# Attention and expert network in one kernel: work in full array mode between narrow matmuls is done in arrays of 128 rows by 32 columns

## The chip, the cores and the metric

The kernel runs on all 8 cores of one Trainium2 chip. Each core has its own TensorE (matrix products, PE in the profile, with its weight loads shown as PEld), VectorE (DVE), ScalarE (ACT), GpSimd (POOL), a SyncE queue (SP) that issues DMAs, an SBUF of 128 partitions and a PSUM of 8 banks. The metric is the device time of the slowest core, in microseconds (us). The kernel before takes 72.65 us, the median of three runs (72.46 to 72.83).

## The reference

```python
x = L0_attn_x                                   # (2, 1024, 128)
xn = _layernorm(x, axis=-1)
# attention: 16 heads of 8, masked where j > i
qkv = xn @ in_proj_w.T + in_proj_b
scores = jnp.einsum('bqhd,bkhd->bhqk', q, k) * d ** (-0.5)
attn = jax.nn.softmax(jnp.where(mask, -jnp.inf, scores), axis=-1)
s = jnp.einsum('bhqk,bkhd->bqhd', attn, v).reshape(b, s, e) @ out_proj_w.T + out_proj_b
# mixture of 8 experts (128 -> 256 -> 128), the two best of each token
probs = jax.nn.softmax(xf @ Wr, axis=-1)
k_vals, k_ids = lax.top_k(probs, 2)
combine = zeros.at[arange(T)[:, None], k_ids].add(k_vals / sum(k_vals))
for wg, wu, wd, ce in experts:
    h = jax.nn.relu(xf @ wg) * (xf @ wu)
    acc = acc + ce[:, None] * (h @ wd)
x = x + s * _silu(acc)
```

## The kernel before

Each core computes 256 tokens (`TOK`), every fourth of one of the two sequences, and reads all 1024 positions of that sequence for its keys and values. It normalises x, turns it, projects keys, queries and values, and then works on two things at once: the attention of its tokens and the expert network of its tokens.

**Attention** goes in four groups `g` of four heads. Keys and queries are cut into bf16 terms and laid out so that a score is a product over 64 rows. Per group there are five units "a" (`score_a`, L883): raw scores with the queries on the partitions, of which DVE takes the maximum ("top", L721). The maxima are cut into three bf16 parts (`split_max`, L690), turned by TensorE (`turn_max`, L910) and added to the query rows by DVE ("place", L742). Then come five units "b" (`score_b`, L918): scores with the keys on the partitions, with the maximum taken off by the product itself. ACT takes their exponentials ("exp", L503), and TensorE weighs the values with them ("pv", `weigh`, L948). Units are numbered through the groups: a 0 to 19, b 0 to 19, pv 0 to 19. Score units share pairs of PSUM banks: the next unit in a pair waits until ACT or DVE has read the one before it (`pair_wait`, L870).

**Experts**: 16 steps `up` (L822) give gate and up products, ACT copies them out (L495, L496), and POOL multiplies them into `hid` (L426). The router's combine weights are turned (`turn_combine`) and spread over the partitions in four steps `wide` of two experts (L843), ACT copies them to `wide_combine` (L487), and POOL scales `hid` by them, one instruction of 128x512 for each expert (L432). Four steps `down` (L857) of two experts each multiply by the down weights and are summed into `z_t` by DVE ("sum", L733 and L736).

**Array modes.** TensorE works in three shapes here. The scores are 64 rows by 64 columns, four products side by side in one array. The weighing has a stationary operand of 128 rows by 18 columns for each of four heads, written to PSUM partitions 0, 32, 64 and 96: arrays of 128 rows by 32 columns, four side by side. All else has 128 rows by 128 columns. A product of float32 operands stands in the trace as two MATMULs with two weight loads; one of bf16 as one of each.

**Order.** There is no dynamic scheduling. The table `AT` gives each step a due time in us, `schedule()` sorts the steps by it into `ORDER`, and each engine walks `ORDER` and issues its own part of each step, so the order on every engine is fixed and each engine works strictly in that order. The steps `turn_max`, `turn_raw`, `combine`, `wide` and `down` share one PSUM bank (`TURN_BANK`): each waits until the step before it in that bank has been read (`turn_bank_wait`, L325).

Of the kernel before, what the change touches and what calls it, by code (L numbers as in the profile page):

```python
# [20 lines left out]
ALU = mybir.AluOpType  # L21
# [3 lines left out]
P = 128  # L25
# [6 lines left out]
TOK = BLOCKS * OWN  # L32
TILES = TOK // P
G = 4
# [3 lines left out]
FC = DFF // P  # L38
# [8 lines left out]
SLOT = P // G  # L47
# [12 lines left out]
PV_BANK, TURN_BANK, WARM_BANK = 6, 7, 5  # L60
# [5 lines left out]
CHUNK = 2  # L66
# [84 lines left out]
for n, what in enumerate(UNITS):  # L151
    free = FIRST_PAIRS if ORDER.index(what) < UPS_LAST + 4 else FIRST_PAIRS + (GU_PAIR,)
    PAIR_OF[what] = min(free, key=lambda pair: max([i for i in range(n) if PAIR_OF[UNITS[i]] == pair], default=-1))
TURNS = [w for w in ORDER if w[0] in ("turn_max", "turn_raw")]

TURN_USES = [w for w in ORDER if w[0] in ("turn_max", "turn_raw", "combine", "wide", "down")]
# [3 lines left out]
def build(nc, x, front, more, w_gate_up, w_down, end, out):  # L160
    ctx = ExitStack()
    with ctx:
# [230 lines left out]
        def _(pool):  # L393
# [28 lines left out]
            for what in ORDER:  # L422
                if what[0] == "hid":
                    s = what[1]
                    pool.wait_ge(up_copied, s + 1)
                    nc.gpsimd.tensor_tensor(hid[:, s // FC, s % FC, :], gate[:, s % GATES, :], up_sb[:, s % GATES, :],  # L426
                                            ALU.mult).then_inc(hid_ready, 1)
                elif what[0] == "scale":
                    e = what[1]
                    pool.wait_ge(hid_ready, (e + 1) * FC)  # L430
                    pool.wait_ge(wide_copied, e // 2 + 1)
                    nc.gpsimd.tensor_tensor(hid[:, e, :, :], hid[:, e, :, :],  # L432
                                            wide_combine[:, e, :].unsqueeze(1).to_broadcast([P, FC, TOK]), ALU.mult)\
                      .then_inc(scaled, 1)
            pool.wait_ge(gated_ready, 1)
            nc.gpsimd.tensor_tensor(o_t[:, 0:P], gated[:, 0:P], x_bias[:, 0:P], ALU.add).then_inc(o_ready[0], 1)  # L436

# [348 lines left out]
        def _(pe):  # L786
# [56 lines left out]
            def wide_combines(what):  # L843

                j = what[1]
                if j == 0:
                    pe.wait_ge(pick_ready, 2)
                    pe.wait_ge(combine_t_ready, 1)
                turn_bank_wait(pe, what)
                for i in range(2):  # L850
                    e = 2 * j + i
                    last = nc.tensor.matmul(ps[:, TURN_BANK, i * TOK:(i + 1) * TOK],  # L852
                                            pick[:, e:e + 1].to_broadcast([P, P]), combine_t[:, :],
                                            start=True, stop=True)
                last.then_inc(wide_done, 1)

            def down(what):  # L857

                c = what[1]
                experts = range(c * CHUNK, (c + 1) * CHUNK)  # L860
                pe.wait_ge(scaled, (c + 1) * CHUNK)
                pe.wait_ge(down_loaded[c * CHUNK // 4], 16)
                turn_bank_wait(pe, what)
                for e in experts:
                    for f in range(FC):
                        last = nc.tensor.matmul(turn_bank, w_d[:, e, f, :], hid[:, e, f, :],  # L866
                                                start=(e == experts[0] and f == 0), stop=(e == experts[-1] and f == FC - 1))
                last.then_inc(down_done, 1)

            def pair_wait(what):  # L870
# [39 lines left out]
            def turn_max(what):  # L910
                g = what[1]
                pe.wait_ge(m_split, g + 1)
                turn_bank_wait(pe, what)
                for q in range(4):
                    last = nc.tensor.transpose(max_turned[:, q * P:(q + 1) * P], m_parts[:, g % 2, q, :], ident_h[:, :])  # L915
                last.then_inc(turned, 1)

            def score_b(what):  # L918
# [151 lines left out]
```

## Time and profile before

| | |
|---|---|
| median of 3 runs | 72.65 us (72.46 to 72.83) |
| the profiled execution's own time | 72.43 us |
| its span, slowest core (core 7) | 70.6 us |
| spans of the eight cores | 70.2 to 70.6 us |
| PE busy | 63.5 us, 1050 MATMULs |
| DVE, ACT, POOL busy | 49.1, 40.1, 31.6 us |
| down products (L866) | 32 MATMULs, 7.9 us |
| turned maxima (L915) | 16 MATMULs, 1.6 us |
| spread combine weights (L852) | 8 MATMULs, 1.6 us |
| weighing (L961) | 256 MATMULs |

The span is from the first to the last instruction of a core. A row of a timeline gives start, busy time, engine, line, operation, operands and the number of instructions merged into it. MATMULs overlap, and a MATMUL's duration reaches well past the start of the next; what one costs is read from the distance of the starts, not from its duration. The granted clock of TensorE was 1.00 on core 7 over the whole span.

### The profile page before, as it was taken

The page shows a single profiled execution, that of the slowest core. Times are in us where ns is not written, and L with a number is a line of the kernel's source. Part 1 is how long each engine was busy: PE and PEld are TensorE (multiplying, and loading weights), DVE is VectorE, ACT ScalarE, POOL GpSimd, SP SyncE. Part 2 cuts the span into 40 slices and gives each one's busy share as a digit, 9 for nine tenths or more (in the row PEclk, how much of TensorE's full clock was granted, in tenths as well). Part 3 has the DMA queues.
Part 4 walks back from the last instruction along what each step waited for, and adds up shares of the span by engine and source line. Part 5 has one row for each costly group of instructions (what it writes and reads, how often), then busy time and mean ns, then how long its engine had stood idle before and what let it go on. Part 6 is the DMA issues. An engine that isn't in the chain of part 4 may idle for free.

```text
span 70.6 us, 2498 instructions; the slowest of 8 cores (70.2 to 70.6 us)
## 1 busy us (share of the span) xinstructions
PE 63.5 (90%) x1050; PEld 45.8 (65%) x1050; DVE 49.1 (69%) x139; ACT 40.1 (57%) x79; POOL 31.6 (45%) x45
## 2 busy tenths in 40 slices
PE   0999489998999999999999999999999999999800
PEld 0999365995858556686467666476777677867500
DVE  1057882889939999996494899898999400795440
ACT  5201575963973435768962686974042999693300
POOL 5999603460894740199966995760000000000020
PEclk9999999999999999999999999999999999999999
DMA  0698899308689999998870000000000000000001
GB/s 0 212 216 255 261 318 311 146 1 149 124 156 99 190 221 225 215 241 194 191 184 21 9 0 9 0 0 9 0 0 9 0 0 9 0 9 0 0 27 47
DMA packets 3610, 7.17 MB, mean 101 GB/s; under 512 B 400, under 2 KB 1680, under 8 KB 3600
## 3 DMA queue, kind: packets, MB, share of 16 engines
q1 hardware_dynamic: 3600, 7.02, 40.7%
q8 instruction: 8, 0.13, 0.7%
q14 instruction: 2, 0.02, 0.1%
HBM read 4.27 MB, written 0.13 MB: 62 GB/s over the span
## 4 chain that ended last, share of the span: by engine, by line
PE 65%; DVE 19%; DMA 5%; ACT 5%; issue 2%; ACTq 0%
PE ps L961 13%; PE ps L832 13%; PE ps L866 11%; PE ps L899 8%; PE ps L933 7%; DMA x_sb<-x 5%; DVE mx L721 5%; DVE bn L539 2%; PE ps L905 2%; DVE k_rest L566 2%; DVE terms L572 2%; PE ps L852 2%; PE ps L915 2%; ACT terms L466 2%; PE ps L806 2%
## 5 line engine op out<-in xcount | busy, mean ns | idle before, releaser
L721 DVE TENSOR_REDUCE mx<-ps 128x2 f32<-128x1024 f32 (+1 forms) x20 | 24.0, 1220 | 3.3 <-PE ps L905 2.3
L503 ACT ACTIVATE probs<-ps 128x1024 f32<-128x1024 f32 (+2 forms) x20 | 17.8, 938 | 8.9 <-PE ps L944 8.6
L832 PE MATMUL ps<-xn_t,w_gu 128*128 128x256 f32 x64 | 16.0, 388 | 0.4 <-ACT up_sb L496 0.4
L426 POOL TENSOR_TENSOR hid<-gate,up_sb 128x256 f32<-128x256 f32 x16 | 11.3, 727 | 5.6 <-ACT up_sb L496 5.4
L832 PEld LDWEIGHTS ps<-xn_t,w_gu 128*128 128x128 f32 x64 | 11.4, 190 | 2.8 <-ACT up_sb L496 0.8
L432 POOL TENSOR_TENSOR hid<-hid,wide_combine 128x512 f32<-128x512 f32 x8 | 10.0, 1275 | 5.0 <-ACT wide_combine L487 5.0
L961 PE MATMUL ps<-probs,v_all 128*18 128x256 f32 (+7 forms) x256 | 10.2, 288 | 0.0
L436 POOL TENSOR_TENSOR o_t<-gated,x_bias 128x128 f32<-128x128 f32 x1 | 0.5, 453 | 20.2 <-DVE gated L781 20.2
L495 ACT ACTIVATE gate<-ps 128x256 f32<-128x256 f32 x16 | 6.1, 383 | 5.4 <-PE ps L832 5.3
L789 PE MATMUL ps<-ident_h 128*128 128x128 bf16 x84 | 7.2, 264 | 1.8 <-POOL ident_h L398 1.7
L899 PE MATMUL ps<-rows 64*64 64x512 bf16 (+1 forms) x96 | 8.2, 354 | 0.1
L789 PEld LDWEIGHTS ps<-ident_h 128*128 128x128 bf16 x84 | 6.8, 123 | 2.0 <-POOL ident_h L398 1.7
L866 PE MATMUL ps<-hid,w_d 128*128 128x256 f32 x32 | 7.9, 391 | 0.0
L961 PEld LDWEIGHTS ps<-probs,v_all 128*18 128x18 f32 x256 | 5.4, 97 | 3.4 <-issue 1.0
L933 PE MATMUL ps<-rows 64*64 64x256 bf16 (+7 forms) x256 | 6.8, 226 | 0.0
L866 PEld LDWEIGHTS ps<-hid,w_d 128*128 128x128 f32 x32 | 5.7, 189 | 1.6 <-issue 0.9
L933 PEld LDWEIGHTS ps<-rows 64*64 64x64 bf16 x256 | 4.6, 107 | 2.4 <-issue 1.3
L496 ACT ACTIVATE up_sb<-ps 128x256 f32<-128x256 f32 x16 | 6.1, 384 | 0.0
L899 PEld LDWEIGHTS ps<-rows 64*64 64x64 bf16 x96 | 2.7, 105 | 3.8 <-issue 2.0
L944 PE MATMUL ps<-ident_h,masks_h 64*64 64x64 bf16 x128 | 4.4, 191 | 0.0
L905 PE MATMUL ps<-masks_h,ident_h 64*64 64x256 bf16 x64 | 4.2, 269 | 0.0
L736 DVE TENSOR_TENSOR z_t<-ps,z_t 128x256 f32<-128x256 f32 x3 | 1.3, 419 | 3.7 <-PE ps L866 3.7
(117 smaller groups left out, 75.0 us busy)
## 6 DMA issues: line engine op xcount, KB each, us to landing
w_gu<-w_gate_up SPq DMA_DIRECT2D x4, 512.0 KB, 9.2
rows<-terms SPq DMA_DIRECT2D x6, 320.0 KB, 6.8
w_d<-w_down SPq DMA_DIRECT2D x2, 512.0 KB, 8.5
x_sb<-x SPq DMA_DIRECT2D x2, 256.0 KB, 3.7
rows<-terms SPq DMA_DIRECT2D x4, 128.0 KB, 3.1
more_sb<-more SPq DMA_DIRECT2D x1, 260.0 KB, 6.0
end_sb<-end SPq DMA_DIRECT2D x1, 192.5 KB, 7.2
front_sb<-front SPq DMA_DIRECT2D x1, 129.0 KB, 3.6
```

Of the source, the lines that this page charges most:

```text
L426: nc.gpsimd.tensor_tensor(hid[:, s // FC, s % FC, :], gate[:, s % GATES, :], up_sb[:, s % GATES, :], ALU.mult).then_inc(hid_ready, 1)
L432: nc.gpsimd.tensor_tensor(hid[:, e, :, :], hid[:, e, :, :], wide_combine[:, e, :].unsqueeze(1).to_broadcast([P, FC, TOK]), ALU.mult)\
L495: nc.scalar.activation(gate[:, s % GATES, :], ps[:, UP_BANKS[s], 0:TOK], ACT.Relu)
L496: nc.scalar.activation(up_sb[:, s % GATES, :], ps[:, UP_BANKS[s], TOK:2 * TOK], ACT.Copy)\
L503: nc.scalar.activation(probs[:, n % PROBS, :, 0:B_COLS[u]], ps[:, pair:pair + 2, 0:B_COLS[u]], ACT.Exp, scale=SCALE).then_inc(exp_done, 1)
L721: nc.vector.tensor_reduce(found, scores, X, ALU.max).then_inc(a_used, 1)
L789: nc.tensor.matmul(ps[:, WARM_BANK, 0:P], ident_h[:, :], ident_h[:, :], start=True, stop=True)
L832: last = nc.tensor.matmul(ps[:, UP_BANKS[s], i * TOK:(i + 1) * TOK], w_gu[:, e, i, c * P:(c + 1) * P], own_t, start=True, stop=True)
L866: last = nc.tensor.matmul(turn_bank, w_d[:, e, f, :], hid[:, e, f, :], start=(e == experts[0] and f == 0), stop=(e == experts[-1] and f == ...
L899: last = nc.tensor.matmul(ps[c * HALF:(c + 1) * HALF, PAIR_OF[what] + r, at:at + keys], rows[pair_rows(r), g * G // 2 + c, own], rows[pair ...
L933: nc.tensor.matmul(ps[side * HALF:(side + 1) * HALF, pair + r, at:at + w], of[:, keys:keys + HALF], of[:, S + kb * OWN:], start=(i == 0 an ...
L961: last = nc.tensor.matmul(ps[h * SLOT:h * SLOT + VW, PV_BANK, kb * OWN:TOK], v_all[:, kb, g * G + h, 0:VW], probs[:, n % PROBS, h % 2, at: ...
```

## The change

Three kinds of step are written either as before or as four products of 32 columns that stand side by side: `turn_max`, `wide` and `down` (the tuple `EITHER`). The new function `columns_of` looks, for such a step, at the nearest TensorE step before and after it in `ORDER` that is not itself of these kinds. If at least one of the two is a `pv` and neither is a step in full array mode (the tuple `WHOLE`), the step is done in four column slices; otherwise as before. Twelve steps are of these kinds; six of them are sliced: `turn_max` 1, 2 and 3, `wide` 3, `down` 2 and `down` 3. A slice takes 32 columns of the stationary operand and the whole moving operand, and writes 32 partitions of the result.

The order of the steps is unchanged. POOL's scaling of an expert is two instructions of 128x256 where it was one of 128x512, for all eight experts, and `down` waits for twice the count.

```diff
+EITHER = ("turn_max", "wide", "down")
+WHOLE = ("turn", "keys", "values", "up", "combine", "turn_raw")
+ON_TENSOR = [w for w in ORDER if w[0] in EITHER + WHOLE + ("a", "b", "pv")]
+def columns_of(what):
+    n = ON_TENSOR.index(what)
+    sides = [next((w[0] for w in side if w[0] not in EITHER), None) for side in (ON_TENSOR[n::-1], ON_TENSOR[n:])]
+    if "pv" in sides and not any(kind in WHOLE for kind in sides):
+        return [slice(m * SLOT, (m + 1) * SLOT) for m in range(G)]
+    return [slice(0, P)]
...
-                    nc.gpsimd.tensor_tensor(hid[:, e, :, :], hid[:, e, :, :],
-                                            wide_combine[:, e, :].unsqueeze(1).to_broadcast([P, FC, TOK]), ALU.mult)\
-                      .then_inc(scaled, 1)
+                    for f in range(FC):
+                        nc.gpsimd.tensor_tensor(hid[:, e, f, :], hid[:, e, f, :], wide_combine[:, e, :], ALU.mult)\
+                          .then_inc(scaled, 1)
...
-                    last = nc.tensor.matmul(ps[:, TURN_BANK, i * TOK:(i + 1) * TOK],
-                                            pick[:, e:e + 1].to_broadcast([P, P]), combine_t[:, :],
-                                            start=True, stop=True)
+                    for at in columns_of(what):
+                        last = nc.tensor.matmul(ps[at, TURN_BANK, i * TOK:(i + 1) * TOK],
+                                                pick[:, e:e + 1].to_broadcast([P, at.stop - at.start]), combine_t[:, :],
+                                                start=True, stop=True)
...
-                pe.wait_ge(scaled, (c + 1) * CHUNK)
+                pe.wait_ge(scaled, (c + 1) * CHUNK * FC)
...
-                        last = nc.tensor.matmul(turn_bank, w_d[:, e, f, :], hid[:, e, f, :],
-                                                start=(e == experts[0] and f == 0), stop=(e == experts[-1] and f == FC - 1))
+                        for at in columns_of(what):
+                            last = nc.tensor.matmul(turn_bank[at, :], w_d[:, e, f, at], hid[:, e, f, :],
+                                                    start=(e == experts[0] and f == 0),
+                                                    stop=(e == experts[-1] and f == FC - 1))
...
-                    last = nc.tensor.transpose(max_turned[:, q * P:(q + 1) * P], m_parts[:, g % 2, q, :], ident_h[:, :])
+                    for at in columns_of(what):
+                        last = nc.tensor.transpose(max_turned[at, q * P:(q + 1) * P], m_parts[:, g % 2, q, at], ident_h[:, :])
```

What stands in TensorE's queue around `down` 2, before the change (`w_d` are the down weights, `v_all` the values, `rows` the score operands):

```order
L944 MATMUL ps<-ident_h,masks_h 64x2x32 x4
L961 MATMUL ps<-probs,v_all 18x128 x4
L961 MATMUL ps<-probs,v_all 18x96 x4
L866 MATMUL ps<-hid,w_d 128x256 x4
L933 MATMUL ps<-rows 64x224 x8
```

and after it:

```order
L963 MATMUL ps<-ident_h,masks_h 64x2x32 x4
L980 MATMUL ps<-probs,v_all 18x128 x4
L980 MATMUL ps<-probs,v_all 18x96 x4
L883 MATMUL ps<-hid,w_d 32x256 x16
L952 MATMUL ps<-rows 64x224 x8
```

The place is the same; four products of 128 columns became sixteen of 32 columns (each is two MATMULs in the trace, being float32), in the shape of the weighing ahead of them. The turning of the third group's maxima, between scores and weighing, in TensorE's queue before the change (`m_parts` are the cut maxima):

```order
L933 MATMUL ps<-rows 64x96 x8
L944 MATMUL ps<-ident_h,masks_h 64x2x32 x8
L915 MATMUL ps<-ident_h,m_parts 128x128 x4
L961 MATMUL ps<-probs,v_all 18x192 x4
L961 MATMUL ps<-probs,v_all 18x160 x4
```

and after it:

```order
L952 MATMUL ps<-rows 64x96 x8
L963 MATMUL ps<-ident_h,masks_h 64x2x32 x8
L934 MATMUL ps<-ident_h,m_parts 32x128 x16
L980 MATMUL ps<-probs,v_all 18x192 x4
L980 MATMUL ps<-probs,v_all 18x160 x4
```

Here too nothing moved in place: four transposes became sixteen, now in the shape of the weighing behind them.

## Rows read from the trace of the kernel before

**Rows 1.** The page: its first line, and the shares of the chain.

```profile
span 70.6 us, 2498 instructions; the slowest of 8 cores (70.2 to 70.6 us)
PE 65%; DVE 19%; DMA 5%; ACT 5%; issue 2%; ACTq 0%
```

**Rows 2.** PE timeline of core 7, start and busy in us: down 2 with its neighbours.

```profile
51.98 0.58 PE L961 MATMUL ps<-probs,v_all 128*18 128x128 f32 x16
52.48 1.99 PE L866 MATMUL ps<-hid,w_d 128*128 128x256 f32 x8
54.41 0.39 PE L933 MATMUL ps<-rows 64*64 64x224 bf16 x8
```

**Rows 3.** PE timeline, narrow windows: first, second and last MATMUL of down 2.

```profile
52.48 0.48 PE L866 MATMUL ps<-hid,w_d 128*128 128x256 f32 x1
...
52.80 0.59 PE L866 MATMUL ps<-hid,w_d 128*128 128x256 f32 x2
...
54.10 0.38 PE L866 MATMUL ps<-hid,w_d 128*128 128x256 f32 x1
```

**Rows 4.** PE timeline: down 3 and the weighing behind it.

```profile
57.86 1.99 PE L866 MATMUL ps<-hid,w_d 128*128 128x256 f32 x8
59.78 1.02 PE L961 MATMUL ps<-probs,v_all 128*18 128x160 f32 x40
```

**Rows 5.** PE timeline, narrow windows: two rounds of pv 5, the first of pv 6.

```profile
44.98 0.41 PE L961 MATMUL ps<-probs,v_all 128*18 128x256 f32 x4
...
45.21 0.40 PE L961 MATMUL ps<-probs,v_all 128*18 128x256 f32 x4
...
45.54 0.39 PE L961 MATMUL ps<-probs,v_all 128*18 128x224 f32 x4
```

**Rows 6.** PE timeline: wide 3 and the weighing behind it.

```profile
43.26 0.39 PE L852 MATMUL ps<-combine_t,pick 128*128 128x256 bf16 x2
43.59 0.58 PE L961 MATMUL ps<-probs,v_all 128*18 128x128 f32 x16
```

**Rows 7.** PE timeline: turn_max 2 and the weighing behind it.

```profile
47.14 0.40 PE L915 MATMUL ps<-ident_h,m_parts 128*128 128x128 bf16 x4
47.47 0.96 PE L961 MATMUL ps<-probs,v_all 128*18 128x192 f32 x32
```

**Rows 8.** PE timeline: turn_max 1, then the units a 11 and a 12.

```profile
40.18 0.40 PE L915 MATMUL ps<-ident_h,m_parts 128*128 128x128 bf16 x4
40.52 0.41 PE L899 MATMUL ps<-rows 64*64 64x512 bf16 x4
...
41.22 0.41 PE L899 MATMUL ps<-rows 64*64 64x512 bf16 x4
```

**Rows 9.** DVE timeline: the maximum of a 10, and the third sum.

```profile
39.24 1.22 DVE L721 TENSOR_REDUCE mx<-ps 128x2 f32<-128x1024 f32 x1
...
54.69 0.42 DVE L736 TENSOR_TENSOR z_t<-ps,z_t 128x256 f32<-128x256 f32 x1
```

**Rows 10.** ACT timeline, narrow windows: the exponentials of b 3, b 6 and b 12.

```profile
40.14 1.02 ACT L503 ACTIVATE probs<-ps 128x1024 f32<-128x1024 f32 x1
...
44.57 0.92 ACT L503 ACTIVATE probs<-ps 128x896 f32<-128x896 f32 x1
...
55.69 0.81 ACT L503 ACTIVATE probs<-ps 128x768 f32<-128x768 f32 x1
```

**Rows 11.** The chain of waits, start and length in us: twelve narrow mask products.

```profile
46.49 0.11 PE ps L944 x12
```

**Rows 12.** Groups by line (busy us, mean ns, idle before): the weighing's weight loads.

```profile
L961 PEld LDWEIGHTS ps<-probs,v_all 128*18 128x18 f32 x256 | 5.4, 97 | 3.4 <-issue 1.0 <-ACT probs L503 0.9
```

**Rows 13.** POOL timeline: two products, the last two scalings; ACT timeline: a gate copy.

```profile
31.06 1.41 POOL L426 TENSOR_TENSOR hid<-gate,up_sb 128x256 f32<-128x256 f32 x2
...
44.60 2.50 POOL L432 TENSOR_TENSOR hid<-hid,wide_combine 128x512 f32<-128x512 f32 x2 [1.31 <-ACT wide_combine L487]
...
32.04 0.38 ACT L495 ACTIVATE gate<-ps 128x256 f32<-128x256 f32 x1 [0.20 <-PE ps L832]
```

## The prediction

> **What bounds the kernel now.** I read the page first: the chain of what ended last lies 65% on PE [rows 1]. The chain in order of time stays on PE through the whole stretch that the change touches. So I went to PE's timeline there, and asked of each place that the change touches how far the next start lies behind what the matmuls stream. Durations don't tell that, since a MATMUL's duration covers the start of the next. The stream of one float32 MATMUL over 256 columns is read inside down 2: six starts lie between 52.80 and 54.10, so 0.216 us each [rows 3]. Others go by columns: 0.108 for 256 columns of bf16 (one pass instead of two), 0.054 for 128.
>
> Against that, down 2 shows three pieces in which nothing streams. Ahead of it: the weighing begins at 51.98 and streams two rounds of 128 and two of 96 columns, 0.38 us, but down 2 begins 0.50 us later [rows 2]; 0.12 is lost in going from arrays of 128 by 32 to 128 by 128. At its first MATMUL: the second start comes 0.32 after the first [rows 3], 0.10 more than the stream, since the 128-column float32 weight load of the second is not hidden yet. Behind it: the scores start 0.31 after the last start [rows 2, 3], so 0.09 for going to 64 by 64. The change aims at such pieces.
>
> **What each place gives.** Four narrow products side by side should take the time of one wide one: the weighing does exactly that, a round of four float32 products over 256 columns starts 0.23 us before the next [rows 5] (0.01 over the stream, its first fill), with 18 columns each instead of 32. So the streaming stays: eight rounds of 0.216 in a down, four of 0.054 in a turning, two of 0.108 in wide 3. What changes is at the edges.
>
> - down 2: the 0.12 ahead goes (the weighing has the same shape), the 0.10 of the first load goes (narrow loads go under the weighing's last rounds), and leaving costs 0.12 (leaving the narrow shape, as above) instead of 0.09, and 0.01 for a fill is not due. 0.31 becomes 0.12: 0.19 to 0.20 saved; I take 0.20.
> - down 3: scores stand ahead, weighing behind. It takes 57.86 to 59.78, 1.92 us [rows 4], of which eight streams are 1.73. The rest, 0.10 of first load and 0.09 of leaving, goes but for a fill of 0.01: 0.18.
> - wide 3: 43.26 to 43.59, 0.33 [rows 6], against 0.216 of stream: 0.11 at most, 0.09 after a fill and the rounding.
> - turn_max 2: 47.14 to 47.47, 0.33 [rows 7], against 0.216: 0.11, less 0.03 for a fill and the four narrow starts of the last round: 0.08. turn_max 3 has the same neighbours: 0.08.
> - turn_max 1: the entry of 0.12 goes, the exit becomes 0.12 from 0.09 to 0.11 (0.34 between the starts [rows 8], 0.216 of stream): about 0.11.
>
> Together 0.74 us less of PE. Not all of it reaches the end, because PE meets waits which today hide in the overlap of the durations.
>
> - turn_max 1 gives nothing. a 11 behind it starts at 40.52 [rows 8]; it needs the bank pair that DVE's maximum of a 10 reads until 39.24 + 1.22 = 40.46 [rows 9], and a semaphore takes some 0.05. That maximum started behind DVE's copy of down 0's sum, which the change leaves alone. And a 12 at 41.22 [rows 8] waits for the exponentials of b 3, until 40.14 + 1.02 = 41.16 [rows 10]. Both are where they were.
> - wide 3 gives 0.09. pv 6 starts at 45.54 although its stream was free at 45.43 [rows 5]: it waits for exp 6, 44.57 + 0.92 = 45.49 [rows 10]. But exp 6 itself waits for b 6, which PE does right behind wide 3, so it moves along.
> - turn_max 2 gives 0.08 and down 2 0.20: behind them each unit's bank is free in time.
> - turn_max 3 gives nothing. It needs the bank of the third sum, which DVE, busy with maxima, reads from 54.69 to 55.11 [rows 9] and reads only 0.17 earlier after the change; and pv 12 behind it starts with exp 12, 55.69 + 0.81 = 56.50 [rows 10], 0.09 later than PE would be ready. ACT's exponentials from 11 on start with b 11, behind down 2 and ahead of turn_max 3, so they carry only what was gained until then.
> - down 3 gives 0.18: exp 17 to 19, on which the last weighing waits, start when PE has scored b 17, behind down 3.
>
> Sum: 0.09 + 0.08 + 0.20 + 0.18 = 0.55 us.
>
> **The scaling in halves.** Two experts take 2.50 us, 1.25 each [rows 13]. A half is bounded below by half of that, 0.63, and above by the whole, 1.25; the nearest row is the product of 256 columns, two in 1.41 us, 0.70 apart [rows 13], so an expert costs 1.40 and POOL does 0.15 us more for each, 1.2 us in all. The last two scalings end at 47.1 [rows 13] and down 3 asks for them at 57.86 [rows 4]: a cover of 10 us. The narrow place is early: the ninth and tenth product of hid start at 31.06 behind the first scaling [rows 13], and ACT's copy at 32.04 overwrites a buffer that waits for the first of them, done near 31.8. It moves by 0.15, to 31.9: nothing. It would bind from 0.25 us more, a half of 0.75; beyond that the copy, and the first exponentials behind it on ACT, come later by the rest, 0.25 us at a half of 0.88.
>
> The profiled execution took 72.43 us around its span of 70.6 [rows 1]; that less 0.55 is 71.88. The median of the runs is 0.22 above that execution, so the forecast is 72.65 - 0.55 = **72.10 us**.
>
> **A rule that speaks against it.** Twelve narrow mask products, each with a weight load of its own, take 0.11 us of the chain [rows 11], 9 ns each; so by this trace sixteen narrow transposes fit into 0.216 us. The Trainium skill ("TensorE: Matmul & The Clock Gate", "Wait — 56ns, not 53.3ns?") says that starts never come closer than about 25 ns; by that a turning of sixteen would be 0.40 us instead of 0.22. The trace disagrees where products stand side by side.
>
> **Rivals.**
>
> *The narrow loads are not hidden in the short rounds.* A load of the weighing takes 97 ns [rows 12]. Were a round of the turning no shorter than a load, it would be 0.10 instead of 0.054, 0.18 more for each turning; wide 3 and the downs have rounds of 0.108 and 0.216 and don't care. turn_max 1 would end 0.07 later and a 12's wait would swallow it; turn_max 2 would lose 0.10 instead of gaining 0.08; turn_max 3's loss lies in pv 12's wait. 0.55 - 0.18 = 0.37: **72.28 us**. For it: the loads are 32 columns wide and not the 18 of any row. Against it: the 9 ns above, with loads of 64 columns. The Trainium skill ("TensorEngine Tiling (Array Packing)", "Restrictions") says that column tiling switches the fast weight load off, which would work in this direction; no row here shows a 32-column load.
>
> *The first load of a down stays exposed.* A down waits for three semaphores, and its first load might not go ahead of the weighing's end. Then 0.10 stays in down 2 and in down 3: 0.35, **72.30 us**. For it: no row has a down behind a weighing in one shape. Against it: all three were met long before.
>
> *All of it arrives.* If the waits move along, 0.74: **71.91 us**. Against it, a 11 and a 12 above.
>
> *Slower: the four slices are not done side by side.* All four stream the same operand (`hid` in down), where the four heads of the weighing have different ones. If they queued, each down would be eight rounds of 4 x 0.216 instead of 0.216, 5.2 us more, and with down 2 and 3 the kernel would take 72.65 + 10.4 = **83 us**; it decides from 0.55 / 16 = 0.034 us more in each of the sixteen rounds, where the gain is gone. Against it: the mask products (L940 to L945) stream one operand into both column halves, and four of them together take what [rows 11] shows.
>
> **How the numbers follow.** Less than 0.5% (0.36 us) either way is what a measurement of this kernel can hardly tell from no change. The forecast has 0.62, its own range 71.95 to 72.25; hidden loads failing 0.15; the exposed first load 0.09; all of it 0.07; queueing, in part at least, 0.04; POOL's halves at over 0.75 us or another new wait 0.03, some tenths slower or level. Faster by over 0.5% is the forecast and the full gain, nearly whole, and a part of the two at 72.3: 0.67. Within: 0.27. Slower: 0.06. The range for 8 in 10 goes from 71.80, which takes in the full gain, to 72.45, which takes in both at 72.3.
>
> **What would show it.** In the changed kernel's trace: down 2 begins 0.38 to 0.40 us after the weighing ahead of it instead of 0.50, and its rounds are 0.216 apart; down 3 to the weighing 1.74 us instead of 1.92; turn_max 2 to pv 7 0.25 instead of 0.33; a 11 and a 12 still at 40.52 and 41.22; pv 12 waiting for exp 12, some 0.1 longer or more; 1140 MATMULs; POOL's halves at about 0.70. Rounds of a turning at 0.10, a second start in down 2 at 0.32, or rounds of a down over 0.22 would each make a step wrong, and so would scores of a 11 that start earlier. If the time is below 71.9 the waits were not fixed; above 72.4 something is late that I hold to be covered.

## The result and the profile after

The changed kernel takes 71.69 us, the median of six runs, and the kernel before, timed beside it, 72.53 us (72.36 to 72.83). The ratio is 0.9861, with an interval of 0.9826 to 0.9897. One of the six runs of the changed kernel (78.89 us) was disturbed and is left out of the ratio; the others lie between 71.48 and 71.98. In a later comparison the ratio was 0.9849 [0.9819, 0.9879]. So the change gives 0.8 to 1.1 us. The forecast was 72.10 us with a range down to 71.80: the direction was right, the gain was larger than forecast by more than the range allowed.

The page of the changed kernel; [rows 1] are its counterparts:

```profile
span 70.0 us, 2686 instructions; the slowest of 8 cores (69.3 to 70.0 us)
...
q8 instruction: 9, 0.15, 0.9%
q14 instruction: 3, 0.02, 0.2%
...
PE 62%; DVE 20%; DMA 6%; ACT 5%; issue 2%; SPq 1%; ACTq 0%
```

q8 and q14 are queues that bring instructions (packets, MB, share of 16 engines' span). On the page of the kernel before they are

```profile
q8 instruction: 8, 0.13, 0.7%
q14 instruction: 2, 0.02, 0.1%
```

The slowest core gained only 0.6 us, but the quickest 0.9 (70.2 to 69.3). The profiled core differs between the two, so spans compare badly here. Every core's time can be cut into pieces at events that both kernels have: the start until the end of exponential 3; the *stretch* from there to the end of exponential 19, the last, in which all sliced steps lie; the *tail* from there to the end of DVE's last addition; and the end, with the last transfer and the barrier of the engines. Of the changed kernel (core 0), ACT's timeline (start and busy time in us) bounds the stretch:

```profile
39.56 1.73 ACT L518 ACTIVATE probs<-ps 128x768 f32<-128x768 f32 x2 [1.88 <-PE ps L963]
...
61.45 1.83 ACT L518 ACTIVATE probs<-ps 128x1024 f32<-128x1024 f32 x2
```

and the last line of the chain of waits (start and length) ends the tail:

```profile
67.17 0.34 DVE o_t L798
```

Exponential 3 ends at 41.29, exponential 19 at 63.28, the addition at 67.51: a stretch of 21.99 and a tail of 4.23 us. Before the change (core 7), exponential 3 ends at 41.16 [rows 10], and the last exponentials are

```profile
61.88 1.83 ACT L503 ACTIVATE probs<-ps 128x1024 f32<-128x1024 f32 x2
```

with the end of the chain at

```profile
67.61 0.34 DVE o_t L783
```

so the stretch was 63.71 - 41.16 = 22.55 and the tail 4.24. Read in the same way, the stretch is 22.54 to 22.55 on each of the eight cores before and 21.98 to 22.01 after. **The stretch gave 0.56 us, where 0.55 was forecast.** The first piece varies from core to core in both kernels (40.77 to 41.29 us) and is untouched.

The rest of the gain lies behind the last addition. SyncE's waits, the last two rows (waited for: us in total, times, longest), before the change:

```profile
SPq L162 <- DMA out<-o_t: 1.2, 1, 1.2
...
SPq L162 <- PEq L162: 0.5, 1, 0.5
```

and after it:

```profile
SPq L177 <- DMA out<-o_t: 1.4, 1, 1.4
...
SPq L177 <- PEq L177: 0.2, 1, 0.2
```

The first row is the output's transfer, 1.2 to 1.4 us on the cores of both kernels. The second is the barrier at the end of the program, in which every engine reports: 0.5 us on all eight cores before, 0.2 on all eight after. Between GpSimd's last two events there, the trace has 0.434 to 0.442 us before and 0.083 to 0.084 after; this *end gap* is 0.35 us shorter. The core whose first piece is the same in both kernels (core 6, 40.78 and 40.77) goes from 70.26 to 69.30: 0.56 + 0.35 + 0.04 from the transfer and less than 0.01 elsewhere.

### The steps in TensorE's timeline

Core 0 of the changed kernel runs 0.12 to 0.13 us late against core 7 of the kernel before, as the first piece says. Start and busy time, changed kernel:

```profile
40.65 0.41 PE L917 MATMUL ps<-rows 64*64 64x512 bf16 x4
...
41.34 0.41 PE L917 MATMUL ps<-rows 64*64 64x512 bf16 x4
...
43.38 0.40 PE L868 MATMUL ps<-combine_t,pick 128*32 128x256 bf16 x8
43.61 0.39 PE L980 MATMUL ps<-probs,v_all 128*18 128x128 f32 x8
...
47.14 0.41 PE L934 MATMUL ps<-ident_h,m_parts 128*32 128x128 bf16 x16
47.38 0.34 PE L980 MATMUL ps<-probs,v_all 128*18 128x192 f32 x4
...
51.92 0.58 PE L980 MATMUL ps<-probs,v_all 128*18 128x128 f32 x16
52.32 1.91 PE L883 MATMUL ps<-hid,w_d 128*32 128x256 f32 x32
54.16 0.39 PE L952 MATMUL ps<-rows 64*64 64x224 bf16 x8
...
55.20 0.41 PE L934 MATMUL ps<-ident_h,m_parts 128*32 128x128 bf16 x16
...
57.60 1.93 PE L883 MATMUL ps<-hid,w_d 128*32 128x256 f32 x32
59.36 0.71 PE L980 MATMUL ps<-probs,v_all 128*18 128x160 f32 x25
```

The distances of the starts, against [rows 2, 4, 6, 7]:

| piece | before | after | gain | forecast |
|---|---|---|---|---|
| wide 3 to the weighing | 0.33 | 0.23 | 0.10 | 0.09 |
| turn_max 2 to the weighing | 0.33 | 0.24 | 0.09 | 0.08 |
| weighing, down 2, to the scores | 2.43 | 2.24 | 0.19 | 0.20 |
| down 3 to the weighing | 1.92 | 1.76 | 0.16 | 0.18 |

The four add up to 0.54 with the rounding of two decimals. The first two rows are a 11 and a 12. Less the 0.12 of the cores they stand at 40.53 and 41.22: where they were [rows 8], though turn_max 1 is now sliced. turn_max 3 starts at 55.20, which on the other core's clock is 0.23 before its old 55.31, although 0.38 had been gained by then; it stands 0.15 behind the end of the third sum (55.05 here). And down 3 begins at 57.60 - 0.12 = 57.48, 0.38 before its old 57.86, which is what the first three rows of the table gave: turn_max 3 added nothing.

### The profile page after: what moved, and what is told of

Same layout as the page of the kernel before. It is cut to its first block, busy times and chain, and to the rows that moved or that the text cites. A ratio compares the mean times of both kernels' runs of the same rounds, so it can differ in the third digit from the quotient of the medians.

```text
span 70.0 us, 2686 instructions; the slowest of 8 cores (69.3 to 70.0 us)
## 1 busy us (share of the span) xinstructions
PE 62.1 (89%) x1140; PEld 44.4 (63%) x1140; DVE 49.2 (70%) x139; ACT 40.0 (57%) x79; POOL 32.7 (47%) x53
## 3 DMA queue, kind: packets, MB, share of 16 engines
HBM read 4.27 MB, written 0.13 MB: 63 GB/s over the span
## 4 chain that ended last, share of the span: by engine, by line
PE 62%; DVE 20%; DMA 6%; ACT 5%; issue 2%; SPq 1%; ACTq 0%
PE ps L847 13%; PE ps L980 12%; PE ps L883 11%; PE ps L917 8%; DVE mx L736 7%; PE ps L952 7%; DMA x_sb<-x 6%; PE ps L923 2%; DVE k_rest L581 2%; DVE terms L587 2%; PE ps L868 2%; ACT terms L481 2%; PE ps L821 2%; PE ps L934 1%; PE ps L963 1%
## 5 line engine op out<-in xcount | busy, mean ns | idle before, releaser
L448 POOL TENSOR_TENSOR hid<-hid,wide_combine 128x256 f32<-128x256 f32 x16 | 11.1, 728 | 4.7 <-ACT wide_combine L502 4.7
L804 PE MATMUL ps<-ident_h 128*128 128x128 bf16 x84 | 6.5, 248 | 1.8 <-POOL ident_h L413 1.7
L883 PE MATMUL ps<-hid,w_d 128*32 128x256 f32 (+1 forms) x80 | 7.8, 382 | 0.0
L804 PEld LDWEIGHTS ps<-ident_h 128*128 128x128 bf16 x84 | 6.1, 114 | 2.0 <-POOL ident_h L413 1.7
L883 PEld LDWEIGHTS ps<-hid,w_d 128*32 128x32 f32 (+1 forms) x80 | 4.8, 126 | 2.1 <-issue 0.7
L554 DVE BATCH_NORM_STATS2 bn<-x_sb 128x6 f32<-128x128 f32 x8 | 1.7, 280 | 3.1 <-DMA x_sb<-x 3.1
```

The source lines that it names most:

```text
L448: nc.gpsimd.tensor_tensor(hid[:, e, f, :], hid[:, e, f, :], wide_combine[:, e, :], ALU.mult)\
L804: nc.tensor.matmul(ps[:, WARM_BANK, 0:P], ident_h[:, :], ident_h[:, :], start=True, stop=True)
L883: last = nc.tensor.matmul(turn_bank[at, :], w_d[:, e, f, at], hid[:, e, f, :], start=(e == experts[0] and f == 0), stop=(e == experts[-1] ...
```

## The experiments

Three things had to be told apart: where the 0.56 comes from, what shortened the barrier, and a third, which came up on the way, a gap in TensorE's queue. The table has what each core's trace gave, with the pieces as above; the ratio is to the kernel before, on the same chip. "Single run" means that there is one time and so no ratio. Four rows (turn_max 1, 3 only; four sliced; down 1 too; slice by slice) come from a comparison on another chip, in which the kernel before took 73.27 us and the changed kernel was not timed; their ratios can't be set beside the changed kernel's, their stretches can.

| kernel | stretch us | tail us | end gap us | ratio |
|---|---|---|---|---|
| before | 22.54 to 22.55 | 4.23 to 4.24 | 0.44 | |
| changed | 21.98 to 22.01 | 4.23 to 4.24, one core 4.61 | 0.08 | 0.9861 [0.9826, 0.9897] |
| changed, again | 21.98 to 22.04 | 4.23 to 4.27 | 0.08 | 0.9849 [0.9819, 0.9879] |
| changed, scaling whole | 21.98 to 21.99 | 4.23, three cores 4.34 to 4.79 | 0.42 | 0.9944 [0.9908, 0.9979] |
| before, halves | 22.54 to 22.55 | 4.23 to 4.24 | 0.08 | 0.9948 [0.9919, 0.9976] |
| before, 8 memsets | 22.54 to 22.55 | 4.23 to 4.24 | 0.08 | 0.9958 [0.9924, 0.9992] |
| before, 2 memsets | 22.54 to 22.55 | 4.24 | 0.08 | single run |
| down 2, 3 only | 22.18, one core 22.24 | 4.23 to 4.24 | 0.08 | 0.9932 [0.9897, 0.9966] |
| turn_max 1, 3 only | 22.54 to 22.55 | 4.23 to 4.24 | 0.08 | single run |
| four sliced | 22.00 to 22.01 | 4.23 to 4.52 | 0.08 | 0.9936 [0.9895, 0.9977] |
| down 1 too | 21.92 to 21.97 | 4.23 to 4.57 | 0.08 | 0.9916 [0.9876, 0.9956] |
| slice by slice | 27.30 to 27.31 | 4.23 to 4.24 | 0.08 | single run |
| four sliced, 54 warming | 22.00 to 22.06 | 4.23 | 0.08 | 1.0016 [0.9988, 1.0044] |
| five sliced, 30 warming | 21.94 to 22.37 | 4.23 to 4.24 | 0.08 | 1.0110 [1.0073, 1.0147] |

### The two parts of the change, apart

The changed kernel with the scaling whole again:

```diff
-                    for f in range(FC):
-                        nc.gpsimd.tensor_tensor(hid[:, e, f, :], hid[:, e, f, :], wide_combine[:, e, :], ALU.mult)\
-                          .then_inc(scaled, 1)
+                    nc.gpsimd.tensor_tensor(hid[:, e, :, :], hid[:, e, :, :],
+                                            wide_combine[:, e, :].unsqueeze(1).to_broadcast([P, FC, TOK]), ALU.mult)\
+                      .then_inc(scaled, 1)
...
-                pe.wait_ge(scaled, (c + 1) * CHUNK * FC)
+                pe.wait_ge(scaled, (c + 1) * CHUNK)
```

> The changed kernel with POOL's scaling whole again (one instruction of 128x512 an expert), all six slicings kept. Two parts of the gain are told apart: the stretch from the end of exp 3 to the end of exp 19 on ACT (22.55 us before, 21.98 changed), and the end, where SP waits for PE's queue after the last store has landed (0.5 us before, 0.2 changed). Theory A (the slices shorten the stretch, POOL's eight further instructions shorten the end): stretch 21.98, wait at the end back at 0.5, time 0.57 us below the kernel before, 0.35 above the changed one. Rival B (the slices, that is PE's longer program, shorten the end too): stretch 21.98, wait at the end 0.2, time as the changed kernel. Rival C (the end differs from run to run by chance): wait at the end mixed over the cores.

Measured: the whole gain of the stretch stays, and the barrier's wait is back at 0.5 us on all eight cores (end gap 0.42), in the last row of SyncE's waits:

```profile
SPq L177 <- PEq L177: 0.5, 1, 0.5
```

The time misses the expectation: a ratio of 0.9944 is 0.41 us below the kernel before, where 0.57 was expected. Three cores have tails of 4.34 to 4.79 us in this run, and the slowest core sets the time; that this is the missing part fits, but was not tested.

The reverse is the kernel before with the same halves and nothing sliced.

> The kernel before with POOL's scaling in halves and nothing else. Theory A: stretch from exp 3 to exp 19 unchanged at 22.55, wait of SP for PE's queue at the end 0.2 instead of 0.5, time 0.35 us below the kernel before. Rival B (PE's program length does it): end 0.5 and time unchanged. Rival D (the halves shorten something in the middle): stretch below 22.55.

Measured: ratio 0.9948, which is 0.38 us; the stretch unchanged, the end gap 0.08 us on all cores. In the traces the two parts of the change are independent: the slices give 0.56 in the stretch, the halves 0.35 at the end.

### Is it the halves, or the number of GpSimd instructions?

Nothing in the barrier works on `hid`. But the page shows one more packet on the instruction queue q14 of the changed kernel, and GpSimd issues eight instructions more. (Over the pages of all runs, q14 has two packets in the kernel before and in the changed kernel with the scaling whole, and three in all others. So it goes with GpSimd's program, and q8, with nine packets in the five kernels of 1140 and more MATMULs and eight in the others, with TensorE's.) So the kernel before got eight one-column memsets into a spare tile, behind its scalings, and later only two:

```diff
+            for i in range(8):
+                nc.gpsimd.memset(spare[:, i:i + 1], 0.0)
```

> The kernel before, scaling whole, with eight memsets of one column on POOL behind the last scaling, in its 20 us of idle time. They do nothing that is used. Theory A in its sharper form (only the number of POOL's instructions matters, by where its instruction fetch falls): POOL's late fetch moves from the end of the program to the middle, the wait at the end is 0.2 instead of 0.5, time 0.35 us below the kernel before, stretch 22.55. Rival E (the size of the halved instructions, not their number, matters): end 0.5 and no change.

> The kernel before with two additional one-column memsets on GpSimd, where the run with eight of them had an end barrier gap of 0.08 us and the kernel before 0.43. Theory E (the 8 KB fetch of instructions stands at a fixed number of instructions, and the kernel before ends just behind that number): either two suffice and the gap is 0.08 us with the stretch still 22.55, or the gap stays at 0.43 and the border lies between two and eight. Rival: the gap shrinks in proportion to the instructions added, to about 0.34 us.

Measured: both have the end gap of 0.08 us with the stretch of 22.55. The eight have a ratio of 0.9958, which is 0.31 us, and the two a single run of 71.88 us, where the kernel before took 72.61. Two tiny instructions do what the eight halves do, so it is neither the work nor in proportion to the number. Where the packet goes is seen in the stretches of core 7, kernel before (us, busy time of each engine with its instructions, granted clock, DMA share, GB/s):

```profile
45.00:47.00 2.00, 2.00 (x89) 1.14 (x84) 1.90 (x7) 1.52 (x3) 2.00 (x2) 1.00 0.00 0
...
70.50:73.00 2.50, 0.00 (x0) 0.00 (x0) 0.00 (x0) 0.00 (x0) 0.00 (x0) 0.62 0.01 3
```

and with the two memsets:

```profile
45.00:47.00 2.00, 2.00 (x88) 1.32 (x80) 1.90 (x8) 1.53 (x3) 1.85 (x4) 1.00 0.02 4
...
70.50:73.00 2.50, 0.00 (x0) 0.00 (x0) 0.00 (x0) 0.00 (x0) 0.00 (x0) 0.70 0.00 0
```

4 GB/s over 2 us are 8 KB, one packet of q14. With the two memsets it starts at 45.48 us, ahead of the memsets themselves (46.70), and the changed kernel, too, has it at 45 to 46 us. In the kernel before it is the last thing in the trace, 3 GB/s over 2.5 us: it starts at 71.23 us on this core, after the span has ended at 70.6, which is why the page counts two packets. On all eight cores it starts about 0.7 us behind GpSimd's last event (70.53 here). So the barrier did not wait for this packet to arrive. The Trainium skill ("Runtime: NRT & Kernel Launch", "Instruction fetch mechanics") says that each engine's sequencer streams its program in blocks over a DMA queue of its own, and that crossing a block is mostly hidden. These traces agree with the first half, with packets of 16 KB on q8 and of 8 KB on q14; where a packet is fetched at the very end, the gap was 0.35 us longer. What is shown is that the number of GpSimd's instructions decides, and that the place of the packet and the gap change together. Why the gap is longer stays open: asking for the packet could cost it, its arrival could not, and no run separates the asking from other things that change with the count.

### Which slices carry the 0.56

Only down 2 and 3 sliced; then only turn_max 1 and 3; then the four on which the forecast counted. All three keep the halves:

```diff
+SLICED = (("down", 2), ("down", 3))
...
 def columns_of(what):
+    if what not in SLICED:
+        return [slice(0, P)]
```

> The changed kernel with only down 2 and down 3 in slices; the three turnings and wide 3 at full width, POOL's halves kept. By the prediction's sum the downs carry 0.20 + 0.18 of the stretch: 22.55 - 0.38 = 22.17 us, and against the changed kernel 0.19 us more (21.98 there). If the turnings and wide 3 gave nothing on the path: 21.98. If their slices carried more than their 0.17: above 22.2. The end as in the changed kernel, 0.2.

> The changed kernel with only turn_max 1 and turn_max 3 in slices; wide 3, turn_max 2 and both downs at full width, POOL's halves kept. The prediction has both give PE about 0.1 us each and the end nothing, since a 11 waits for the maximum of a 10, a 12 for exp 3 and pv 12 for exp 12: stretch from exp 3 to exp 19 22.55, as before. If they reach the end: 22.35 to 22.45. Tail from exp 19 to the last addition 4.23 on all cores.

> The changed kernel without the slicing of turn_max 1 and turn_max 3 (wide 3, turn_max 2, down 2, down 3 stay sliced, POOL's halves kept). Two questions. Do the two turnings give nothing: then the stretch is 21.98 to 22.00, as changed; else up to 22.1. And does the length of PE's program matter: in the changed kernel and in e1 some cores (1 of 8 and 3 of 8) show PE without instructions for 0.3 to 0.5 us in the last weighings, always at the same instruction. Theory F (that instruction is the first of a block of PE's program that is fetched late; 24 MATMULs and their loads fewer move it behind the last weighing, where the block has long come): tail from exp 19 to the last addition 4.23 on all 8 cores, time 0.0 to 0.3 below the changed kernel. Rival G (disturbance of single executions): tails of 4.3 and more on some cores here too.

Measured: the downs alone give 22.55 - 22.18 = 0.37 (forecast 0.38), the two turnings alone nothing (22.55), the four 0.54, which leaves 0.02 for the two turnings beside them. With only the downs sliced, wide 3 costs what it did in [rows 6] (core 6):

```profile
43.23 0.39 PE L873 MATMUL ps<-combine_t,pick 128*128 128x256 bf16 x2
43.55 0.58 PE L985 MATMUL ps<-probs,v_all 128*18 128x128 f32 x16
```

The changed kernel with down 1 sliced as well, which stands between scores:

```diff
-    if "pv" in sides and not any(kind in WHOLE for kind in sides):
+    if ("pv" in sides or what == ("down", 1)) and not any(kind in WHOLE for kind in sides):
```

> The changed kernel with down 1 in slices too, which stands between two a units, so both changes of shape stay: from 64 by 64 to 128 by 32 and back instead of 128 by 128. Theory (exposed first load of 0.10 goes, leaving costs 0.02 more): stretch 21.98 - 0.09 = 21.90. Rival: the bank of b 11 or DVE's maxima hold it, 21.98. Theory F on the program's length: 24 MATMULs more put the late block earlier into the last weighings, so more cores show the gap there, in the stretch's last exponentials or in the tail; then its time is not below the changed kernel's. Rival G: gaps as rare as in the changed kernel.

Measured: the stretch is 21.92 to 21.97, 0.06 shorter than the changed kernel's on most cores, where 0.09 was expected. Three of the eight cores have a long tail (4.30 to 4.57), where the changed kernel had one. Whether the total is better is not known, as the changed kernel was not timed beside it.

### Side by side only for neighbours in the queue

The changed kernel with the loops of a sliced `down` turned, so that each slice does its eight products in a row:

```diff
-                for e in experts:
-                    for f in range(FC):
-                        for at in columns_of(what):
+                for at in columns_of(what):
+                    for e in experts:
+                        for f in range(FC):
```

> The changed kernel with the loops of down turned round: all products of one column slice, then of the next, so that neighbours in the queue use the same 32 columns. It measures what the sliced downs rest on. If only neighbours in the queue run side by side: each of down 2 and down 3 takes four times its 1.73 us, 6.9 us, and the stretch grows by some 10 us, less what waits give back. If products of other slices are let past: near 21.98.

Measured: 77.22 us, and a stretch of 27.30, 5.3 longer, about half of what was expected for full queueing. The same 32 MATMULs of down 2, on core 7:

```profile
52.59 4.57 PE L883 MATMUL ps<-hid,w_d 128*32 128x256 f32 x32
57.09 0.29 PE L952 MATMUL ps<-rows 64*64 64x224 bf16 x4
```

4.50 us to the scores instead of 1.84. One after the other, 32 streams of 0.216 would be 6.9 us, so some products of different slices still overlap, but the fourfold overlap is gone. This is the prediction's rival of queueing slices, in part: the order of the loops inside `down` is what keeps it away.

### A gap at a fixed place of TensorE's queue

In the run with the scaling whole, core 2 had a tail of 4.79 instead of 4.23. Its chain of waits:

```profile
61.91 0.95 PE ps L980 x34
62.86 0.51 issue
63.37 0.63 PE ps L980 x15
```

TensorE stands for half a microsecond in the middle of the last weighing and waits for nothing that the trace has. The changed kernel's core 3 has the same, 0.32 us. Theory F, above, took it for a fixed place in TensorE's program and expected it to do no harm once it lies behind the last weighing. The run with four slicings, which has 24 MATMULs less, missed that: six of its eight cores have tails of 4.36 to 4.52, and the gap (0.26 us in the chain of core 4) stands behind the weighing, in another line. But counted from the front it is the same place. MATMULs up to the gap and from there on, changed kernel, core 3 (the columns are the stretch, busy time with the count, clock, DMA share, GB/s):

```profile
0.00:63.40 63.40, 60.27 (x1102) 1.00 0.47 111
63.40:71.00 7.60, 3.24 (x38) 0.84 0.07 19
```

and with four slicings, core 4:

```profile
0.00:65.10 65.10, 61.13 (x1101) 0.98 0.46 108
65.10:71.00 5.90, 2.20 (x15) 0.92 0.08 22
```

The first 1101 or 1102 MATMULs lie ahead of it, and the kernels with fewer than that (1050 before, 1074 and 1098 in the runs with two slicings each) have tails of 4.23 to 4.24 on every core. Having more is not enough to show it: the slice-by-slice kernel has 1140 and tails of 4.23 to 4.24 on all eight. To test this without touching the end of the program, 18 of the warming products at the start were taken out of the four-sliced version, which leaves 1098 MATMULs, and 42 out of a version with down 1 in addition:

```diff
-WARMING = 72
+WARMING = 54
```

> The changed kernel without the slicing of the turned maxima 1 and 3 (four sliced steps are left: wide pieces 3, turned maxima 2, down products 2 and 3), and with 54 instead of 72 warming matmuls at the start, so that TensorE's queue is 42 instructions shorter than in the changed kernel and 18 shorter than in the run with the same four slicings. Theory A (the stretch gains come from these four): the stretch from exponential 3 to exponential 19 takes 22.01 us. Theory G (the gap without an instruction stands at a fixed place of TensorE's queue, about row 1133, and a queue that ends there never meets it): the tail from exponential 19 to the last addition is 4.23 us on all eight cores, where the same four slicings with 72 warming matmuls had 4.5 on six cores. The kernel is then 0 to 0.3 us below the changed one. Rival: the gap goes with the amount of TensorE work behind the last weighing, and the tails stay at 4.3 to 4.5 us. Rival: fewer warming matmuls bring a lower granted clock at the start, and exponential 3 ends later than 41.3 us.

> Five sliced steps (wide pieces 3, turned maxima 2, down products 1, 2 and 3) and 30 instead of 72 warming matmuls, so that TensorE's queue has the same length as in the run before this one. Theory A: the stretch from exponential 3 to 19 takes 21.93 us, as with all seven slicings. Theory G: tails of 4.23 us on all cores, since the queue ends at the place of the gap. Rival: 30 warming matmuls are too few to hold the clock until the first loads are in, exponential 3 then ends later than 41.3 us and the kernel is slower than the changed one.

> The changed kernel once more, on the same chip as the two versions above, to compare with them. All theories: stretch 21.98 to 22.01 us, end barrier gap 0.08 us, ratio to the kernel before 0.985 to 0.994. Theory G: a tail above 4.23 us on at least one core.

Measured: with the queue that short the tail is 4.23 to 4.24 us on all sixteen cores of the two, where four slicings with all warming products had 4.36 to 4.52 on six of eight (on the other chip). Over all runs, a tail above 4.25 us stands on none of the 64 cores of the eight kernels with at most 1098 MATMULs, and on 15 of the 48 cores of those with more. So the place in the queue is what matters, as theory G has it. The same kind of gap stands at an earlier place as well, behind the 594th MATMUL, in the version with 30 warming products (core 4, the chain of waits and then the stretch up to the gap):

```profile
48.52 0.75 PE ps L985 x18
49.27 0.14 issue
49.41 0.36 PE ps L985 x11
```

```profile
0.00:49.40 49.40, 43.95 (x594) 1.00 0.59 141
```

Its cores 3 and 5 lose time at that MATMUL too, and these three are the cores whose stretch is 22.09 to 22.37 instead of 21.94 to 21.95. The count is from the front of the queue, although 42 warming products are missing there.

But neither version is faster, since the rival came true as well. Core 7 with 54 warming products, TensorE's timeline of the warming and the first transposes:

```profile
1.67 4.88 PE L809 MATMUL ps<-ident_h 128*128 128x128 bf16 x54 [1.67 <-POOL ident_h L418]
8.65 1.93 PE L818 MATMUL ps<-ident,xn 128*128 128x128 f32 x8 [2.10 <-DVE xn L576]
```

and its granted clock (the figure behind the count) in two stretches:

```profile
9.00:10.00 1.00, 1.00 (x7) 0.50 1.08 307
10.00:11.00 1.00, 1.00 (x4) 0.50 1.07 315
```

The same of core 0 of the changed kernel, from the same comparison, first the timeline:

```profile
1.67 6.05 PE L804 MATMUL ps<-ident_h 128*128 128x128 bf16 x72 [1.67 <-POOL ident_h L413]
9.06 1.09 PE L813 MATMUL ps<-ident,xn 128*128 128x128 f32 x8 [1.33 <-DVE xn L571]
```

then the stretch:

```profile
9.00:10.00 1.00, 0.94 (x8) 1.00 0.99 311
```

After an idle time of 2.10 us the granted clock is 0.50, the level of 1.2 GHz, and eight transposes take 1.93 us; after 1.33 us it is 1.00 (2.4 GHz) and they take 1.09. On the seven other cores with 54 warming products the idle time is 1.08 to 1.87 us and the clock 1.00. Exponential 3 then ends at 42.19 on core 7, where the seven others have 40.8 to 41.1. In each of the twelve executions at least one core took 70.6 us or more, against at most 70.0 in any execution of the changed kernel beside it. With 30 warming products exponential 3 is late on all cores (41.94 to 42.69), and the kernel is 1.1% slower than before.

The changed kernel itself, run again, shows tails of 4.23 to 4.27 us: it hardly met the gap there. It remains open why the gap opens on some cores and runs and not on others. The instruction queue points to the fetching of instructions. Of the 24 cores of the changed kernel, its repetition and the one with the scaling whole, seven start the MATMUL behind the 1102nd later than the rest do, by 0.13 to 0.70 us. On these seven the ninth packet of q8 starts at 64.9 to 65.4 us, on the seventeen others at 63.0 to 64.4. As it starts 2 us behind the gap, its arrival did not end the gap. So fetch and gap go together here too, and what TensorE waited for is not shown.

## Why the prediction was wrong

**What held.** The argument on TensorE held with its numbers. Both edges of down 2, the exposed first load, the hidden narrow loads in rounds of about 0.056 (0.054 in the forecast), the turning at 0.24 instead of 0.33: each distance is in the trace within 0.02 us. The waits were named rightly: turn_max 1 and 3 gave nothing alone and 0.02 beside the others, and a 11 and a 12 did not move. The sum of 0.55 came as 0.56. The rivals about loads fell, since turn_max 2 would have shown 0.43 or down 2 another 0.10, and so did the 0.40 us for sixteen narrow transposes. *All of it arrives* would have been 0.74 in the stretch; the time of 71.69 looks like that case (71.91), and the prediction's own sign, that a time below 71.9 means that the waits were not fixed, pointed the wrong way: they were fixed, and the stretch has 0.56.

**What failed** is the step "The scaling in halves". It weighed the halves as work: 1.40 us for an expert instead of 1.25, under a cover of 10 us. That part was right. Four halves take 2.79 us, 0.70 each as taken, and the two last scalings end at 45.06 + 2.79 = 47.85, 10 us ahead of down 3; the gate copy stands at 32.16, its old 32.04 and the 0.12 of the core:

```profile
45.06 2.79 POOL L448 TENSOR_TENSOR hid<-hid,wide_combine 128x256 f32<-128x256 f32 x4 [1.09 <-ACT wide_combine L502]
...
32.16 0.38 ACT L510 ACTIVATE gate<-ps 128x256 f32<-128x256 f32 x1 [0.21 <-PE ps L847]
```

But from "it is covered" the prediction went on to "the halves are worth nothing", without asking what eight more instructions do to the program itself. With them the last fetch of GpSimd's instructions moves from behind the end to 45 us and the gap in the end barrier shrinks from 0.44 to 0.08 us: 0.35 us, from their number alone, as two memsets give the same. The sum of 72.65 - 0.55 should have been 72.65 - 0.55 - 0.35 = 71.75; with the kernel before at 72.53 in the comparison it is 71.63, and 71.69 was measured. The trace of the kernel before has both signs: 0.5 us of barrier wait, and 3 GB/s of traffic when all engines have stopped. The row was small and at the end, and the prediction used no row from there. That two instructions more would be enough, nothing in that trace says.

**The range** took its lower end, 71.80, from the full gain on TensorE alone. As the eight halves were given a chance of costing something and none of gaining, no term reached below that. Its other silent assumption, that 90 more MATMULs are harmless if they stream side by side, is nearly true: they carry TensorE's queue over the place of the gap, which cost the changed kernel 0.37 us on one core of eight in one profiled execution and 0.03 of the tail at most in the other.

## What to carry to other kernels

For a short product of 128 columns next to a stretch of narrow side-by-side products, ask what the edges cost: here entering 0.12, leaving 0.09, first float32 load 0.10 us, and writing it as four interleaved slices of 32 columns recovers most of it, 0.09 to 0.19 us a step, if the slices are neighbours in the queue. Then ask at each place which semaphore is met next, as two of the six sliced steps bought next to nothing. And before an instruction count is called free, look at the barrier's waits at the end of the trace and at the packets of the instruction queues: here two instructions more were worth 0.35 us, where the slices gave 0.56.

## What the runs showed of the hardware

- Side-by-side execution depends on the neighbours in TensorE's queue: 32 MATMULs of 32 columns took 1.84 us with the four slices interleaved and 4.50 us slice by slice.
- Sixteen transposes of 128x32, each with its own load, go in 0.24 us, 15 ns each; their loads of 32 columns (96 ns in the trace) are hidden even in rounds of 0.056 us.
- Two more instructions of 128x1 on GpSimd shortened the gap between its last two events from 0.44 to 0.08 us on all eight cores.
- TensorE can stand for 0.26 to 0.51 us behind its 1101st or 1102nd MATMUL, and for 0.14 us behind its 594th, on some cores, with nothing waited for in the trace.
- With 54 instead of 72 warming products one core of eight had an idle time of 2.10 us and then a granted clock of 0.50, and was over a microsecond later at exponential 3 than the seven others.
